# Local attention with a condition row: how the score products are collected, and the order of work around the second softmax

## The chip, the cores and the metric

The kernel runs on all 8 cores of one Trainium2 chip. The metric is the device time in microseconds (us) of the slowest core. Each core computes 512 of the 4 x 1024 tokens by itself; nothing passes between cores.

## The reference

```python
q = (x @ WQ_w + WQ_b).reshape(B, L, 16, 64)          # x: (4, 1024, 512)
k = (x @ WK_w + WK_b).reshape(B, L, 16, 64)
ak, av = cond @ WK_w + WK_b, cond @ WV_w + WV_b      # one row per batch
k_shift = stack([pad(k)[:, t:L + t] for t in range(3)], axis=3)
K = concatenate([ak, k_shift], axis=3)               # four taps
V = concatenate([av, k_shift], axis=3)
alphas = softmax(einsum('blhd,blhjd->blhj', q, K) / 8, axis=-1)
att = einsum('blhj,blhjd->blhd', alphas, V).reshape(B, L, 1024)
return x + att @ WO_w + WO_b
```

Every token attends to four keys: the condition row and its own, its left and its right neighbour. The softmax over the four runs in each of 16 heads.

## The kernel before

**Tiling.** A core works on two halves (h = 0, 1) of 256 tokens. The 1024 channels of queries and keys are cut into NC = 8 groups of 128 (c = 0 to 7), each holding 8 channels of every head; channels lie on partitions, tokens in the free dimension. Operands of matrix products are split into a high and a low part, and each product is three passes (high by high, high by low, low by high).

**A half, step by step.** For each c TensorE makes keys_of(h, c) and queries_of(h, c) in PSUM (L334). ScalarE copies the keys out less the condition's key (keys_out, L520). VectorE multiplies the queries with three shifted windows of the keys (score_terms, L619): 128 x 768 products. The sum over a head's channels is taken in two ways. The first `summed(h)` groups are added on VectorE (sum_scores, L628) and then given once to TensorE; the remaining ones go to TensorE one by one. collect_scores (L394) is that product with a 0/1 table; it adds into the logits of the softmax in PSUM, each collect being 8 matmul records. The number of groups added on VectorE is SUMMED = 7 in the first half (so two collects) and SECOND_SUMMED = 3 in the second (so six collects). The first collect of a half carries a fourth, zero tap and is 256 columns wide, the others 192.

**Softmax.** VectorE takes the peak (L663) and the shifted logits (L665) in logits_shifted(h), ScalarE the exponential (exp_of, L529), VectorE the norm and the weights (softmax_weights, L670 to L678), and TensorE spreads them from heads to channels (spread_weights, L405 and L407).

**Values and output.** Per c: value_terms (VectorE, L638), a sum over taps on GpSimd (pair_taps L792, add_value L799), or on VectorE for (1, 0) and (1, 7) (own_value, L645), att_hi (value_high, ScalarE, L535), att_lo (value_low, VectorE, L650). output_of(h, c, t) is then three matmuls of 512 columns (L429, L430, L433) into the output tile of tokens 128 t of half h. At the very end last_rows_of takes the last tile's c = 6, 7 in two column halves (L416 to L418), VectorE adds the residual (L685, L690), and the sync engine stores.

**Order.** Each engine runs a list written out by hand, in order; a wait holds everything behind it on that engine. TensorE's list mixes second-half projections, the first half's late collects, the spreads and the first half's outputs, so that something of the first half fills the second half's softmax. GpSimd also makes the low parts of the weights (L760), four condition products (L771), and two small tensors (L785, L786) that wait for ScalarE's condition sums (cond_sum, L524); ScalarE's list has those sums behind exp_of(0) and keys_out(1, 0).

**Buffers.** The score products rotate through four slots, n % 4 with n counted over both halves; slot 0 also takes the VectorE sum that is handed to the first collect. Two slots share memory with the token input. PSUM accumulators `score_sum` sit in the bank of the spread weights (h = 0) and in a logits bank (h = 1), which is why score_terms(1, 0) waits for the first softmax.

Of the kernel before, what the change touches and what calls it, by code (L numbers as in the profile page):

```python
# [47 lines left out]
NC = CH // P  # L48
# [5 lines left out]
TAPS = 3  # L54
# [5 lines left out]
S_SLOTS = 4  # L60
# [24 lines left out]
LAST_CS = (NC - 2, NC - 1)  # L85


SUMMED = 7
FIRST_COLLECTS = 1 + NC - SUMMED

SECOND_SUMMED = 3
SECOND_COLLECTS = 1 + NC - SECOND_SUMMED


POOL_COND = [4, 5, 6, 7]
# [6 lines left out]
def build(nc, xT, wts, cond_rows, bo_rows, biases_in, tables_in, out):  # L102
    with ExitStack() as ctx:
# [151 lines left out]
        def summed(h):  # L255

            return (SUMMED, SECOND_SUMMED)[h]

        def collected(h, c):
            return h * FIRST_COLLECTS + max(c - summed(h) + 2, 0)  # L260

        def raw_slot(item):
            n = ORDER[item]
# [62 lines left out]
        def _(pe):  # L326
# [54 lines left out]
            def collect_scores(h, c):  # L381
                n = SEQ[h, c]
                first = c == summed(h) - 1
                if first:

                    pe.wait_ge(tables_in_sb, 16)
                    pe.wait_ge(score_sum_ready, SUMMED - 1 + h * (SECOND_SUMMED - 1))
                    src = score_term[0]
                else:
                    pe.wait_ge(score_term_ready, n + 1)  # L390
                    src = score_term[n % S_SLOTS]
                taps = TAPS + 1 if first else TAPS
                for g in range(GROUPS):
                    mm = pe.matmul(logits[h][g * STRIP:(g + 1) * STRIP, 0:taps], collect[:, 0:STRIP], src[:, 0:taps, group(g)],  # L394
                                   start=first, stop=c == NC - 1)
                mm.then_inc(scores_collected, 1)
# [53 lines left out]
            pe.wait_ge(x_hi_ready, sum(X_PIECES))  # L450
            for c in range(NC):
                keys_of(1, c)
                if c == 0:
                    for cc in range(SUMMED - 1, NC):
                        collect_scores(0, cc)
                if c == 4:
                    collect_scores(1, SECOND_SUMMED - 1)
                if c == 7:
                    for cc in range(SECOND_SUMMED, NC - 1):
                        collect_scores(1, cc)  # L460
                if c == 2:
                    spread_weights(0)
                queries_of(1, c)

            for c in range(NC - 1):
                output_of(0, c, 0)
                if c == 1:
                    collect_scores(1, NC - 1)
            pe.wait_ge(score_term_ready, 2 * NC)
            output_of(0, 0, 1)  # L470
            output_of(0, 1, 1)
            spread_weights(1)
            output_of(0, NC - 1, 0)
            for c in range(2, NC - 2):
                output_of(0, c, 1)

            pe.wait_ge(k_ready, 2 * NC)
# [14 lines left out]
        def _(act):  # L492
# [71 lines left out]
            for c in range(NC):  # L564
# [6 lines left out]
                for item in islice(ahead, 2 if c == 0 else 1):  # L571
                    weight_high(item)
            value_high(0, 5)
            value_high(0, 6)
            exp_of(1)
            value_high(0, 7)
            for c in range(NC):
                value_high(1, c)
# [2 lines left out]
        def _(dve):  # L581
# [19 lines left out]

            def score_terms(h, c):
                n = SEQ[h, c]
                dst = score_sum[h] if c == 0 else score_term[n % S_SLOTS][:, 0:TAPS]
                if h == 0 and c >= S_SLOTS + 1:

                    dve.wait_ge(score_sum_ready, c - S_SLOTS)
                if h == 1 and c == 0:

                    dve.wait_ge(group_alpha_ready, 1)  # L610
                if h == 1:

                    dve.wait_ge(score_sum_ready, SUMMED - 1 + min(max(c - S_SLOTS, 0), SECOND_SUMMED - 1))
                    dve.wait_ge(scores_collected, collected(h, c - S_SLOTS) if c > S_SLOTS else FIRST_COLLECTS + (c == S_SLOTS))
                dve.wait_ge(q_done, n + 1)
                dve.wait_ge(k_ready, n + 1)
                if n == 0:
                    dve.wait_ge(small_in, 16)
                dve.scalar_tensor_tensor(dst, each_tap(ps_q[n % 2][:, 0:HALF]),  # L619
                                         bq[:, c:c + 1], window(c, h), ALU.add, ALU.mult).then_inc(score_term_ready, 1)  # L620

            def sum_scores(h, c):

                dve.wait_ge(score_term_ready, SEQ[h, c] + 1)
                if c > 1:
                    dve.wait_ge(score_sum_ready, h * (SUMMED - 1) + c - 1)
                dst = score_term[0][:, 0:TAPS] if c == summed(h) - 1 else score_sum[h]
                dve.tensor_tensor(dst, score_sum[h], score_term[c % S_SLOTS][:, 0:TAPS],  # L628
                                  ALU.add).then_inc(score_sum_ready, 1)

            def value_terms(h, c):
# [98 lines left out]
                value_low(0, c - 2)  # L730
            value_terms(0, 7)
            score_terms(1, 7)
            value_low(0, 5)
            logits_shifted(1)
            value_low(0, 6)
            softmax_weights(1)
            value_low(0, 7)
            value_terms(1, 0)
            value_terms(1, 1)
# [2 lines left out]
            for c in range(3, NC):  # L742
                value_low(1, c - 3)
                value_terms(1, c)
            own_value(1, NC - 1)
            for c in range(NC - 3, NC):
                value_low(1, c)
            for t in range(TILES - 1):
                add_residual(t).then_inc(out_ready, 1)
# [138 lines left out]
```

## Time and profile before

| what | value |
|---|---|
| median of 3 runs | 89.15 us (88.94 to 89.22) |
| profiled execution, its own time | 88.63 us |
| its span (slowest core, 5) | 86.9 us; cores from 85.9 to 86.9 us |
| granted TensorE clock, means of the cores | 0.997 to 1.000 |
| TensorE busy | 81.3 us, 94% of the span |
| VectorE busy | 65.0 us, 75% |
| GpSimd busy | 59.7 us, 69% |
| ScalarE busy | 38.6 us, 44% |
| HBM read, written | 11.93 MB, 1.05 MB |

All profile times are us from the start of the span of the slowest core, in one profiled execution. PE is TensorE, DVE VectorE, ACT ScalarE, POOL GpSimd. A row of a timeline gives start, duration, engine, source line, the tile written and the tiles read, and in brackets idle time and what ended it. Neighbouring instructions of VectorE overlap by a few hundredths of a microsecond up to 0.1, so that spacing is a little under duration; a matmul's duration includes its drain, so spacing counts for TensorE too.

### The profile page before, as it was taken

The page shows a single profiled execution, that of the slowest core. Times are in us where ns is not written, and L with a number is a line of the kernel's source. Part 1 is how long each engine was busy: PE and PEld are TensorE (multiplying, and loading weights), DVE is VectorE, ACT ScalarE, POOL GpSimd, SP SyncE. Part 2 cuts the span into 40 slices and gives each one's busy share as a digit, 9 for nine tenths or more (in the row PEclk, how much of TensorE's full clock was granted, in tenths as well). Part 3 has the DMA queues.
Part 4 walks back from the last instruction along what each step waited for, and adds up shares of the span by engine and source line. Part 5 has one row for each costly group of instructions (what it writes and reads, how often), then busy time and mean ns, then how long its engine had stood idle before and what let it go on. Part 6 is the DMA issues. An engine that isn't in the chain of part 4 may idle for free.

```text
span 86.9 us, 1573 instructions; the slowest of 8 cores (85.9 to 86.9 us)
## 1 busy us (share of the span) xinstructions
PE 81.3 (94%) x578; PEld 71.2 (82%) x578; DVE 65.0 (75%) x96; ACT 38.6 (44%) x94; POOL 59.7 (69%) x64
## 2 busy tenths in 40 slices
PE   5997799999999999999999999999999999998970
PEld 4774699999999997999997999886888856785860
DVE  2063344587659886977999999997973999999880
ACT  6422986744977170998064266312500042334000
POOL 0000399999989999439999999999950389994000
PEclk9999999999999999999999999999999999999998
DMA  2989999899989765397864000000008970000075
GB/s 26 288 146 284 285 285 336 220 283 216 274 220 381 221 249 142 109 279 188 251 226 125 6 0 0 0 8 0 4 8 129 197 142 8 0 0 0 25 281 177
DMA packets 7447, 13.07 MB, mean 150 GB/s; under 512 B 912, under 2 KB 1296, under 8 KB 7440
## 3 DMA queue, kind: packets, MB, share of 16 engines
q1 hardware_dynamic: 6912, 11.93, 47.8%
q0 software_dynamic: 528, 1.05, 7.1%
q8 instruction: 4, 0.07, 0.4%
q14 instruction: 3, 0.02, 0.1%
HBM read 11.93 MB, written 1.05 MB: 149 GB/s over the span
## 4 chain that ended last, share of the span: by engine, by line
PE 70%; DVE 15%; DMA 8%; issue 2%; SPq 1%; ACT 0%
PE ps_k L334 27%; PE ps_q L334 26%; DMA x_raw<-in_xT 8%; DVE wk_lo L650 5%; DVE value_terms_apart L638 5%; PE ps_o L394 4%; DVE value L645 2%; DVE x_raw L638 2%; PE ps_o L429 2%; PE ps_o L433 2%; PE ps_o L430 2%; PE ps_k L433 1%; PE ps_s L407 1%; SPq L295 1%; PE ps_s L405 1%
## 5 line engine op out<-in xcount | busy, mean ns | idle before, releaser
L760 POOL TENSOR_TENSOR wk_lo<-raw,wk_hi 128x512 fp32r<-128x512 f32 x7 | 9.1, 1298 | 10.1 <-ACT wk_hi L496 10.1
L638 DVE SCALAR_TENSOR_TENSOR value_terms_apart<-keys,key_to_value,ps_s 128x768 f32<-128x768 f32 x12 | 12.0, 1004 | 1.7 <-PE ps_s L407 1.7
L792 POOL TENSOR_TENSOR pair_value<-value_terms_apart 128x256 f32<-128x256 f32 x11 | 9.5, 863 | 4.8 <-DVE value_terms_apart L638 4.7
L619 DVE SCALAR_TENSOR_TENSOR score_terms_apart<-ps_q,biases,keys 128x768 f32<-128x768 f32 x8 | 8.1, 1014 | 4.7 <-PE ps_q L334 3.5
L520 ACT ACTIVATE keys<-ps_k,neg_cond_key 128x257 f32<-128x257 f32 (+1 forms) x16 | 7.6, 474 | 8.5 <-PE ps_k L334 8.5
L334 PE MATMUL ps_k<-x_hi,wk_hi 128*128 128x258 f32 (+1 forms) x64 | 10.8, 287 | 0.6 <-ACT x_hi L503 0.6
L334 PE MATMUL ps_q<-x_hi,wq_hi 128*128 128x256 f32 x64 | 10.8, 288 | 0.4 <-ACT wq_hi L496 0.4
L334 PE MATMUL ps_k<-x_lo,wk_hi 128*128 128x258 f32 (+1 forms) x64 | 10.9, 287 | 0.0
L334 PE MATMUL ps_k<-x_hi,wk_lo 128*128 128x258 f32 (+1 forms) x64 | 10.5, 283 | 0.2 <-DVE wk_lo L593 0.2
L334 PE MATMUL ps_q<-x_hi,wq_lo 128*128 128x256 f32 x64 | 10.5, 284 | 0.0
L334 PE MATMUL ps_q<-x_lo,wq_hi 128*128 128x256 f32 x64 | 10.4, 281 | 0.0
L760 POOL TENSOR_TENSOR wo_lo<-raw,wo_hi 128x512 fp32r<-128x512 f32 x8 | 10.3, 1296 | 0.1
L334 PEld LDWEIGHTS ps_q<-x_hi,wq_hi 128*128 128x128 f32 x64 | 8.7, 189 | 1.9 <-issue 1.0
L535 ACT ACTIVATE wk_hi<-value,cond_value_biased 128x256 fp32r<-128x256 f32 x8 | 4.1, 509 | 13.0 <-POOL value L799 6.8
L334 PEld LDWEIGHTS ps_k<-x_hi,wk_hi 128*128 128x128 f32 x64 | 8.9, 189 | 1.0 <-ACT x_hi L503 0.8
L799 POOL TENSOR_TENSOR value<-pair_value,value_terms_apart 128x256 f32<-128x256 f32 x11 | 8.6, 782 | 1.4
L334 PEld LDWEIGHTS ps_k<-x_lo,wk_hi 128*128 128x128 f32 x64 | 9.1, 190 | 0.2 <-DVE x_lo L599 0.2
L334 PEld LDWEIGHTS ps_k<-x_hi,wk_lo 128*128 128x128 f32 x64 | 8.8, 190 | 0.4 <-DVE wk_lo L593 0.4
L760 POOL TENSOR_TENSOR wq_lo<-raw,wq_hi 128x512 fp32r<-128x512 f32 x7 | 9.1, 1296 | 0.0
L334 PEld LDWEIGHTS ps_q<-x_hi,wq_lo 128*128 128x128 f32 x64 | 8.8, 189 | 0.2 <-DVE wq_lo L593 0.2
L334 PEld LDWEIGHTS ps_q<-x_lo,wq_hi 128*128 128x128 f32 x64 | 8.9, 189 | 0.0
L433 PE MATMUL ps_k<-wo_hi,wk_lo 128*128 128x512 f32 x14 | 5.9, 420 | 0.5 <-DVE wk_lo L650 0.4
(103 smaller groups left out, 166.7 us busy)
## 6 DMA issues: line engine op xcount, KB each, us to landing
raw<-in_wk SPq DMA_DIRECT2D x8, 256.0 KB, 5.3
raw<-in_wq SPq DMA_DIRECT2D x8, 256.0 KB, 5.4
raw<-in_wv SPq DMA_DIRECT2D x8, 256.0 KB, 5.6
raw<-in_wo SPq DMA_DIRECT2D x8, 256.0 KB, 4.1
x_raw<-in_xT SPq DMA_DIRECT2D x4, 264.0 KB, 6.3
raw<-in_x SPq DMA_DIRECT2D x4, 256.0 KB, 3.8
raw<-in_bo POOLq DMA_DIRECT2D x1, 1024.0 KB, 9.9
out<-raw SPq DMA_DIRECT2D x3, 256.0 KB, 2.2
```

The source lines that it names most:

```text
L334: mm = pe.matmul(dst, stat[a](k), mov[b](k), start=(a, b, k) == (0, 0, 0), stop=(a, b, k) == (1, 0, KC - 1))
L394: mm = pe.matmul(logits[h][g * STRIP:(g + 1) * STRIP, 0:taps], collect[:, 0:STRIP], src[:, 0:taps, group(g)], start=first, stop=c == NC - 1)
L429: pe.matmul(dst, hi, w_hi["o"][:, c, :], start=c == 0, stop=False)
L433: mm = pe.matmul(dst, lo, w_hi["o"][:, c, :], start=False, stop=c == NC - 1)
L520: act.activation(dst, src, ACT.Identity, bias=neg_cond_key[:, c:c + 1]).then_inc(k_ready, 1)
L535: act.activation(att_hi[h][:, c, :], value[:, SEQ[h, c] % VALS, :], ACT.Identity, bias=cond_value_biased[:, c:c + 1]).then_inc(att_hi_read ...
L619: dve.scalar_tensor_tensor(dst, each_tap(ps_q[n % 2][:, 0:HALF]), bq[:, c:c + 1], window(c, h), ALU.add, ALU.mult).then_inc(score_term_rea ...
L638: dve.scalar_tensor_tensor(value_term[n % V_SLOTS], window(c, h), key_to_value[:, c:c + 1], alpha, ALU.add, ALU.mult).then_inc(value_term_ ...
L650: dve.scalar_tensor_tensor(att_lo[h][:, c, :], value[:, SEQ[h, c] % VALS, :], cond_value_biased[:, c:c + 1], att_hi[h][:, c, :].bitcast(F3 ...
L760: pool.tensor_tensor(w_lo[w][:, c, :], raw_slot(item), w_hi[w][:, c, :].bitcast(F32), ALU.subtract).then_inc(w_low_pool, 1)
L792: pool.tensor_tensor(pair_value[:, n % PAIRS, :], own[:, 0, :], own[:, 1, :], ALU.add).then_inc(pair_ready, 1)
L799: pool.tensor_tensor(value[:, seq % VALS, :], pair_value[:, n % PAIRS, :], value_term[seq % V_SLOTS][:, 2, :], ALU.add).then_inc(pool_valu ...
```

## The change

Three things are changed together.

- **First half.** SUMMED becomes 8: VectorE also adds the eighth product (one more sum_scores), and TensorE collects once, behind queries_of(1, 0) instead of twice ahead of it.
- **Second half, slots and collects.** The products of the second half get a table of slots (0, 1, 2, 3, 1, 2, 0, 3), so that a slot freed by a VectorE sum is taken again first. The waits of score_terms follow it. The six collects move from 1 + 4 + 1 (behind keys_of(1, 4), behind keys_of(1, 7), behind the second output) to 3 + 3 (behind keys_of(1, 6), behind the first output).
- **Second softmax.** Two outputs of the first half, (0, 6, 0) and (0, 1, 1), move from ahead of spread_weights(1) to behind it. On VectorE logits_shifted(1) and softmax_weights(1) each move ahead of one value_low, on ScalarE exp_of(1) ahead of one value_high. At the end value_low(1, 5) moves ahead of own_value(1, 7).

```diff
--- before.py
+++ after.py
@@ -85,11 +85,12 @@
 LAST_CS = (NC - 2, NC - 1)
 
 
-SUMMED = 7
+SUMMED = NC
 FIRST_COLLECTS = 1 + NC - SUMMED
 
 SECOND_SUMMED = 3
 SECOND_COLLECTS = 1 + NC - SECOND_SUMMED
+SECOND_SLOTS = (0, 1, 2, 3, 1, 2, 0, 3)
 
 
 POOL_COND = [4, 5, 6, 7]
@@ -256,8 +257,9 @@
 
             return (SUMMED, SECOND_SUMMED)[h]
 
-        def collected(h, c):
-            return h * FIRST_COLLECTS + max(c - summed(h) + 2, 0)
+        def score_slot(h, c):
+
+            return score_term[SECOND_SLOTS[c] if h else c % S_SLOTS]
 
         def raw_slot(item):
             n = ORDER[item]
@@ -388,7 +390,7 @@
                     src = score_term[0]
                 else:
                     pe.wait_ge(score_term_ready, n + 1)
-                    src = score_term[n % S_SLOTS]
+                    src = score_slot(h, c)
                 taps = TAPS + 1 if first else TAPS
                 for g in range(GROUPS):
                     mm = pe.matmul(logits[h][g * STRIP:(g + 1) * STRIP, 0:taps], collect[:, 0:STRIP], src[:, 0:taps, group(g)],
@@ -450,28 +452,26 @@
             pe.wait_ge(x_hi_ready, sum(X_PIECES))
             for c in range(NC):
                 keys_of(1, c)
-                if c == 0:
-                    for cc in range(SUMMED - 1, NC):
-                        collect_scores(0, cc)
-                if c == 4:
-                    collect_scores(1, SECOND_SUMMED - 1)
-                if c == 7:
-                    for cc in range(SECOND_SUMMED, NC - 1):
+                if c == 6:
+                    for cc in range(SECOND_SUMMED - 1, 5):
                         collect_scores(1, cc)
                 if c == 2:
                     spread_weights(0)
                 queries_of(1, c)
-
-            for c in range(NC - 1):
+                if c == 0:
+                    collect_scores(0, NC - 1)
+
+            for c in range(NC - 2):
                 output_of(0, c, 0)
-                if c == 1:
-                    collect_scores(1, NC - 1)
+                if c == 0:
+                    for cc in range(5, NC):
+                        collect_scores(1, cc)
             pe.wait_ge(score_term_ready, 2 * NC)
             output_of(0, 0, 1)
-            output_of(0, 1, 1)
             spread_weights(1)
-            output_of(0, NC - 1, 0)
-            for c in range(2, NC - 2):
+            for c in range(NC - 2, NC):
+                output_of(0, c, 0)
+            for c in range(1, NC - 2):
                 output_of(0, c, 1)
 
             pe.wait_ge(k_ready, 2 * NC)
@@ -571,8 +571,8 @@
                 for item in islice(ahead, 2 if c == 0 else 1):
                     weight_high(item)
             value_high(0, 5)
+            exp_of(1)
             value_high(0, 6)
-            exp_of(1)
             value_high(0, 7)
             for c in range(NC):
                 value_high(1, c)
@@ -601,7 +601,7 @@
 
             def score_terms(h, c):
                 n = SEQ[h, c]
-                dst = score_sum[h] if c == 0 else score_term[n % S_SLOTS][:, 0:TAPS]
+                dst = score_sum[h] if c == 0 else score_slot(h, c)[:, 0:TAPS]
                 if h == 0 and c >= S_SLOTS + 1:
 
                     dve.wait_ge(score_sum_ready, c - S_SLOTS)
@@ -610,8 +610,8 @@
                     dve.wait_ge(group_alpha_ready, 1)
                 if h == 1:
 
-                    dve.wait_ge(score_sum_ready, SUMMED - 1 + min(max(c - S_SLOTS, 0), SECOND_SUMMED - 1))
-                    dve.wait_ge(scores_collected, collected(h, c - S_SLOTS) if c > S_SLOTS else FIRST_COLLECTS + (c == S_SLOTS))
+                    dve.wait_ge(scores_collected, FIRST_COLLECTS + max(c - (NC - 3), 0))
+                    dve.wait_ge(score_sum_ready, SUMMED - 1 + (SECOND_SUMMED - 1 if c > SECOND_SUMMED else 0))
                 dve.wait_ge(q_done, n + 1)
                 dve.wait_ge(k_ready, n + 1)
                 if n == 0:
@@ -625,7 +625,7 @@
                 if c > 1:
                     dve.wait_ge(score_sum_ready, h * (SUMMED - 1) + c - 1)
                 dst = score_term[0][:, 0:TAPS] if c == summed(h) - 1 else score_sum[h]
-                dve.tensor_tensor(dst, score_sum[h], score_term[c % S_SLOTS][:, 0:TAPS],
+                dve.tensor_tensor(dst, score_sum[h], score_slot(h, c)[:, 0:TAPS],
                                   ALU.add).then_inc(score_sum_ready, 1)
 
             def value_terms(h, c):
@@ -730,10 +730,10 @@
                 value_low(0, c - 2)
             value_terms(0, 7)
             score_terms(1, 7)
+            logits_shifted(1)
             value_low(0, 5)
-            logits_shifted(1)
+            softmax_weights(1)
             value_low(0, 6)
-            softmax_weights(1)
             value_low(0, 7)
             value_terms(1, 0)
             value_terms(1, 1)
@@ -742,8 +742,9 @@
             for c in range(3, NC):
                 value_low(1, c - 3)
                 value_terms(1, c)
+            value_low(1, NC - 3)
             own_value(1, NC - 1)
-            for c in range(NC - 3, NC):
+            for c in range(NC - 2, NC):
                 value_low(1, c)
             for t in range(TILES - 1):
                 add_residual(t).then_inc(out_ready, 1)
```

## Rows read from the trace of the kernel before

**Rows 1.** One stretch of the table by stages, core 5: us, busy of each engine, granted TensorE clock, DMA share, GB/s.

```profile
58.00:67.00 9.00, 9.00 (x53) 7.20 (x52) 6.45 (x13) 1.95 (x4) 5.61 (x7) 1.00 0.20 30
```

**Rows 2.** The chain that ended last, in order of time: start us, us, what.

```profile
32.94 0.89 PE ps_o L394 x16
33.84 1.62 PE ps_q L334 x12
...
43.52 1.43 PE ps_q L334 x12
...
46.38 0.57 PE ps_o L394 x8
...
55.70 1.44 PE ps_o L394 x32
...
58.76 0.23 PE ps_o L429
...
60.15 0.46 PE ps_o L394 x8
60.62 0.43 PE ps_o L429
```

**Rows 3.** VectorE in order of time, first softmax: start us, us, what, idle before.

```profile
29.80 0.96 DVE L628 TENSOR_TENSOR first_score_term<-ps_s,score_terms_apart 128x768 f32<-128x768 f32 x1
...
31.62 1.02 DVE L619 SCALAR_TENSOR_TENSOR x_raw<-ps_q,biases,keys 128x768 f32<-128x768 f32 x1 [0.26 <-issue]
...
33.90 0.42 DVE L663 TENSOR_REDUCE peak<-ps_o 128x64 f32<-128x256 f32 x1 [0.67 <-PE ps_o L394]
...
39.58 1.02 DVE L619 SCALAR_TENSOR_TENSOR score_terms_apart<-ps_q,biases,keys 128x768 f32<-128x768 f32 x1 [0.89 <-ACT keys L520]
```

**Rows 4.** GpSimd in order of time, where it waits in the first softmax.

```profile
38.18 0.20 POOL L785 TENSOR_TENSOR key_to_value<-cond_key,cond_value 128x8 f32<-128x8 f32 x1 [2.36 <-ACT raw L524]
```

**Rows 5.** VectorE in order of time, around the second softmax.

```profile
54.22 0.48 DVE L650 SCALAR_TENSOR_TENSOR att_lo<-value,cond_value_biased,att_hi 128x256 fp32r<-128x256 f32 x1
...
56.74 0.94 DVE L650 SCALAR_TENSOR_TENSOR att_lo<-value,cond_value_biased,att_hi 128x256 fp32r<-128x256 f32 x1 [0.20 <-ACT att_hi L535]
57.60 1.00 DVE L638 SCALAR_TENSOR_TENSOR x_raw<-keys,key_to_value,ps_s 128x768 f32<-128x768 f32 x1
58.97 1.02 DVE L619 SCALAR_TENSOR_TENSOR x_raw<-ps_q,biases,keys 128x768 f32<-128x768 f32 x1 [0.36 <-PE ps_q L334]
...
60.68 0.43 DVE L663 TENSOR_REDUCE peak<-ps_o 128x64 f32<-128x256 f32 x1 [0.31 <-PE ps_o L394]
...
63.95 0.42 DVE L678 SCALAR_TENSOR_TENSOR group_alpha<-whole_alpha,tables,ps_o 128x192 fp32r<-128x192 f32 x1
```

**Rows 6.** The same view of core 2, one row.

```profile
53.29 1.05 DVE L650 SCALAR_TENSOR_TENSOR att_lo<-value,cond_value_biased,att_hi 128x256 fp32r<-128x256 f32 x1
```

**Rows 7.** TensorE in order of time, after the second spread.

```profile
66.28 0.48 PE L429 MATMUL ps_o<-wo_hi,att_hi 128*128 128x512 f32 x1
...
67.06 0.40 PE L429 MATMUL ps_q<-wo_hi,att_hi 128*128 128x512 f32 x1
...
69.12 0.39 PE L429 MATMUL ps_q<-wo_hi,att_hi 128*128 128x512 f32 x1
...
70.06 0.47 PE L429 MATMUL ps_k<-wo_hi,wk_hi 128*128 128x512 f32 x1
...
82.56 0.28 PE L416 MATMUL ps_k<-wo_hi,wk_hi 128*128 128x256 f32 x1
```

**Rows 8.** VectorE in order of time, the end.

```profile
78.68 1.03 DVE L645 TENSOR_REDUCE value<-x_raw 128x256 f32<-128x768 f32 x1
79.64 1.26 DVE L650 SCALAR_TENSOR_TENSOR wk_lo<-value,cond_value_biased,wk_hi 128x256 fp32r<-128x256 f32 x3
...
82.76 1.47 DVE L685 TENSOR_TENSOR raw<-ps_k,raw 128x512 f32<-128x512 f32 x3 [0.67 <-PE ps_k L433]
84.27 0.42 DVE L690 TENSOR_TENSOR raw<-ps_q,raw 128x256 f32<-128x256 f32 x1
```

## The prediction, made before the changed kernel was run

> **What bounds the kernel now.** I read the busy shares first, then the chain that ended last, then each engine's timeline. From the ninth microsecond on, TensorE has nearly no gap: in the stretch around the second softmax it is busy 9.00 of 9.00 us [rows 1], and the chain is TensorE's own list up to the second spread [rows 2]. So up to there the time of any step is the sum of what stands ahead of it in TensorE's list, plus what TensorE waits for. From the spread on, the chain runs over VectorE (values of the second half), with TensorE beside it: it would take an output of three matmuls every 0.69 us ((69.12 - 67.06) / 3 [rows 7]), but has 1.5 us of holes between 70.06 and 82.56: 12.50 us for 16 outputs, which are 11.0 us of work. Another 0.25 us lies ahead of 70.06: five outputs from 66.28 take 0.78 + 4 x 0.69 and end at 69.81 [rows 7]. TensorE and VectorE are about equally long there, so both ends must be worked out.
>
> VectorE has little room too. Between the first softmax and the last score product it waits 0.89 us for ScalarE's keys near the start [rows 3], 0.24 and 0.20 us for att_hi (the second in [rows 5]), and 0.36 us for the last queries [rows 5]. GpSimd's value sums begin behind key_to_value, which waited 2.36 us for ScalarE's condition sums [rows 4]; those stand behind exp_of(0) in ScalarE's list.
>
> **Part 1, one collect in the first half.** TensorE from 32.94 on: before, the two collects take 0.89 and queries_of(1, 0) 1.62, the 0.19 above the usual 1.43 being the price of starting again after a collect [rows 2]. After: queries at once, 1.43; a single collect of the four-tap form, 0.57 [rows 2]; 0.19 for the restart behind it. That is 1.43 + 0.57 + 0.19 = 2.19 against 0.89 + 1.62 = 2.51, a saving of **0.32 us**. The added sum on VectorE costs 0.96 [rows 3]; it starts behind the product of 31.62 and ends at about 33.6, ahead of TensorE at 34.37, so the collect does not wait. But the first softmax does: before, the peak starts at 33.90, just behind a collect that ends at 33.83; after, the collect ends at 32.94 + 1.43 + 0.57 = 34.94 and the peak starts at 35.00. It is **1.10 us late**.
>
> Who else is late? On VectorE everything behind it: the softmax, score_terms(1, 0). On ScalarE exp_of(0), and queued behind it keys_out(1, 0), the four condition sums and keys_out(1, 1), so the 0.89 wait [rows 3] does not absorb it, as its releaser moves along. On GpSimd key_to_value [rows 4] and the value sums, so the two small att_hi waits do not absorb it either. SyncE's loads of the output weights wait for VectorE's and ScalarE's use of the slots and go out 1.0 to 1.1 us later; they have several us before use, as their low parts on GpSimd are late by the same amount. TensorE does not wait: each query group needs the product of two groups before; score_terms(1, 2), late by 1.1, ends near 44.5 and queries_of(1, 4) starts at 45.9.
>
> **Part 2, collects at other places.** The collect at 46.38 and its restart go: 0.57 + 0.19 = 0.76. The four collects of 55.70 (1.44) become three ahead of queries_of(1, 6), one of the wider form. A lone narrow collect takes 0.46 and further ones (1.44 - 0.46) / 3 = 0.33 each [rows 2], so three take 0.57 + 0.66 = 1.23: 0.21 less. The third needs score_terms(1, 4), which ends near 51.8, when TensorE is just at the first. Query group 7 then ends at 58.76 - 0.32 - 0.76 - 0.21 = 57.47. One output (0.69) leads to 58.16, two more collects (0.46 + 0.33) to 58.95.
>
> Now comes the new wait. The last collect needs score_terms(1, 7). Before, VectorE could have started it at 58.60 and waited 0.36 for the queries [rows 5]; after, the queries are ready at 57.47, and VectorE comes at 58.55 + 1.10 = 59.65 and ends at 60.67. TensorE stands from 58.95 to 60.78: **1.8 us of idle time**. Behind it in TensorE's queue are the outputs, the spread, everything. The last collect ends 0.63 behind the product (before: 59.99 to 60.62 [rows 2, 5]), so at 61.30.
>
> **Part 3, the second spread.** Before, from 60.62 to the end of the spread at 66.28 stand seven outputs and the spread, 5.66 us; after, six outputs: 5.66 - 0.69 = 4.97. The spread ends at 66.27: the same time. Its other operand: group_alpha ends 63.95 + 0.42 - 60.68 = 3.69 behind the peak [rows 5], after at 61.36 + 3.69 = 65.05, and TensorE is at the spread at 65.45, so it does not wait. The value_lows and exp that change places lie beside TensorE's outputs and cost nothing; the cover is 0.4 us.
>
> **Part 4, the tail.** TensorE has seven outputs, not five, from 66.27: 0.78 + 6 x 0.69 = 4.90, so it comes to the second half's outputs at 71.17, not 70.06. The two moved outputs fill holes: every att_lo is now there before TensorE needs it, so the 16 outputs take 11.0 us, to 82.16 against 82.56. TensorE's side of the end is **0.40 us earlier**. VectorE's side: value_low(1, 5) ahead of own_value(1, 7) runs beside GpSimd's last sum. Its price is bounded by a quick one, 0.48 at 54.22, and a slow one, 0.94 at 56.74 [rows 5]; I take the slow one, as GpSimd is adding at that moment. Started again behind it, own_value(1, 7) goes from 78.68 to about 79.4 and ends at 80.45; ScalarE's att_hi and the last value_low end near 81.5, not 80.90. The 0.67 us that VectorE waited in the residual additions [rows 8] takes this up, and the last addition starts near 84.05, not 84.27: **0.2 us earlier**. The later side decides: -0.2, and -0.4 if that value_low is quick.
>
> **Sum.** For TensorE's whole list: -0.32 in the first half; the same six collects of the second half with one restart fewer and better grouping, 3.04 before (0.57 + 1.44 + 0.46 + 3 x 0.19) against 2.86 (1.23 + 0.79 + 0.46 + 2 x 0.19), -0.18; +1.83 idle; -1.75 of holes: -0.42, which agrees with the -0.40 found step by step. VectorE's side allows only -0.2. I take -0.25. The profiled execution would take 88.63 - 0.25 = 88.4; its time is 0.52 below the median of the runs shown, so by the median 89.15 - 0.25 = **88.9 us**.
>
> **Rivals.**
>
> *A value_low turns slow on the way (ends slower).* Core 2 has value_low(0, 3) at 1.05 us [rows 6] where core 5 has 0.48 [rows 5]. Before, VectorE's 0.36 of room in front of the last score product swallowed nearly all of that; after, nothing does, as TensorE stands waiting for this product. One such place on the slowest core costs 0.4 to 0.5 and gives about +0.2 (89.35); two give +0.65 (89.8). It decides from 0.25 us on. For it: six of the eight value_lows of the first half lie ahead of or beside GpSimd work. Against it: both engines shift by the same 1.10, so they should meet as before. The Trainium skill, "SBUF — State Buffer", section "SBUF: two separate sides", says that VectorE with two SBUF inputs and GpSimd lock one port pair for a whole instruction, so the other stands still; the trace agrees, with two distinct durations, 0.48 and 0.94 to 1.05.
>
> *The lateness shrinks on the way.* A slow value_low (56.74 [rows 5]) meets a gap in GpSimd's list and turns quick, or a part of 1.10 is made up in the waits. Then the idle time of 1.8 falls by as much, and the softmax and the end with it: 0.45 us gives -0.7, 88.45 us; all of it would give -1.35, 87.8. Against it: every wait of VectorE in between is for an engine that is late too.
>
> *The clock falls.* The granted clock is 1.00, the 2.4 GHz level, in the stretch that would hold the idle 1.8 us [rows 1], with TensorE fully busy there. If it fell to the 1.2 GHz level for the six outputs behind the wait, each would take 0.69 us more: +4.1 us, 93.0 us; a single output so slowed already cancels the gain. The Trainium skill, "TensorE: Matmul & The Clock Gate", Part 1, says that an idle TensorE is put back to 1.2 GHz. No stretch of this trace that holds matmuls shows the lower level.
>
> *It does not do what it says.* If first-half collects and queries cost the same in either order, the 0.32 goes and the result is 0 to +0.1, 89.2.
>
> **How the numbers follow.** About 0.3% (0.27 us) is what a measurement of this kernel can tell from no change. Forecast as worked out: 0.50, own range 88.6 to 89.2, half of it beyond the 0.27, half within. A value_low slow in one place: 0.15, within; in two or more: 0.12, slower. Lateness shrinks: 0.15, faster. Clock: 0.05, slower. No saving from the collects: 0.03, within. So faster 0.25 + 0.15 = 0.40 and slower 0.17 from the cases; I move 0.05 of the within to slower for other late instructions, since the new wait has no cover: faster 0.40, same 0.38, slower 0.22. The range runs from 88.1 (about half way to a full recovery) to 89.8 (two slow value_lows); only the clock and the extremes of the two rivals are outside.
>
> **What the next profile would show.** Right: the first peak of core 5 is 1.1 us later; TensorE has one idle stretch of 1.8 us just ahead of the last collect, released by VectorE's product at about 60.7; the second spread ends where it did, near 66.3; TensorE shows no holes over 0.1 us from 71 to 82; the last product of the tail starts 0.4 us earlier and the last addition 0.2. Wrong: an idle stretch much under 1.8 (the lateness was absorbed, so Part 1's queue argument fails); group_alpha as the releaser of the spread (Part 3's cover of 0.4 gone); holes in front of att_lo matmuls in the tail (Part 4); granted clock under 1.00. The sign hangs on one difference: 1.75 us of holes filled and 0.5 us of collects saved against 1.83 us of idle time that follows VectorE's lateness one to one.

## The result and the profile after

| | before | changed |
|---|---|---|
| median, same session | 88.99 us (6 runs, 88.56 to 89.22) | 90.25 us (6 runs, 89.59 to 92.12) |
| ratio to before, 95% interval | | 1.0126 (1.0074 to 1.0178) |
| profiled execution, span of its slowest core | 88.63, 86.9 | 89.59, 87.8 |

The change makes the kernel 1.3% slower; 0.3% faster was forecast (88.9 us, range up to 89.8). The ratio is taken over fast executions alone: of the changed kernel's six it leaves out 90.00, 91.35 and 92.12 us, where one die was slower as a whole or the time stood more than 1.5% above the shortest. Yet the profiled execution shows nearly everything that was forecast. First rows of its core table, and then VectorE of core 7 (start us, us, what, idle before). Core 7 began its dense work 1.14 us later than core 5 did before: its fourth score product starts at 21.16, before it was at 20.02. All readings below are taken from that product.

```profile
core 0: 86.4 us, clock 0.997
core 4: 86.2 us, clock 1.000
core 5: 87.3 us, clock 1.000
core 7: 87.8 us, clock 1.000
```

```profile
21.16 1.02 DVE L619 SCALAR_TENSOR_TENSOR x_raw<-ps_q,biases,keys 128x768 f32<-128x768 f32 x1 [0.87 <-PE ps_q L336]
...
33.82 0.96 DVE L628 TENSOR_TENSOR first_score_term<-ps_s,x_raw 128x768 f32<-128x768 f32 x1
...
36.15 0.42 DVE L663 TENSOR_REDUCE peak<-ps_o 128x64 f32<-128x256 f32 x1 [0.77 <-PE ps_o L396]
...
58.99 0.94 DVE L650 SCALAR_TENSOR_TENSOR att_lo<-value,cond_value_biased,att_hi 128x256 fp32r<-128x256 f32 x1 [0.21 <-ACT att_hi L535]
...
60.78 1.00 DVE L619 SCALAR_TENSOR_TENSOR x_raw<-ps_q,biases,keys 128x768 f32<-128x768 f32 x1
...
62.44 0.43 DVE L663 TENSOR_REDUCE peak<-ps_o 128x64 f32<-128x256 f32 x1 [0.65 <-PE ps_o L396]
...
65.75 0.41 DVE L678 SCALAR_TENSOR_TENSOR group_alpha<-whole_alpha,tables,ps_o 128x192 fp32r<-128x192 f32 x1
...
79.66 0.92 DVE L650 SCALAR_TENSOR_TENSOR wk_lo<-value,cond_value_biased,wk_hi 128x256 fp32r<-128x256 f32 x1
...
85.10 0.42 DVE L690 TENSOR_TENSOR raw<-ps_q,raw 128x256 f32<-128x256 f32 x1
```

Against [rows 3, 5, 8]: the first peak comes 14.99 us behind the fourth product, not 13.88; the last product at 39.62, not 38.95, and without a wait; the last addition at 63.94, not 64.25 (all counted from the fourth product). TensorE of the same core:

```profile
59.60 0.51 PE L396 MATMUL ps_o<-first_score_term,tables 128*32 128x192 f32 x8
61.84 0.53 PE L396 MATMUL ps_o<-x_raw,tables 128*32 128x192 f32 x8 [1.73 <-DVE x_raw L619]
...
66.54 0.56 PE L407 MATMUL ps_s<-group_alpha,spread 128*128 128x128 f32 x4
...
72.25 0.39 PE L431 MATMUL ps_k<-wo_hi,wk_hi 128*128 128x512 f32 x1
...
83.14 0.28 PE L418 MATMUL ps_k<-wo_hi,wk_hi 128*128 128x256 f32 x1
```

There is the new wait, 1.73 us ahead of the last collect, released by VectorE's last product; on the eight cores it takes 1.56 to 1.73 us. The 16 outputs of the tail take 83.14 - 72.25 = 10.89 us, where they took 12.50 [rows 7]. So the body of a core, from the fourth score product to the last addition, is shorter: 63.75 to 63.94 us on the eight cores, before 64.25 to 64.29. This execution lost its time at the start, where a weight came late to core 7 (ScalarE's row). Why is open; starts differ in the other kernels too.

```profile
11.14 0.63 ACT L496 ACTIVATE wk_hi<-raw 128x512 fp32r<-128x512 f32 x1 [2.62 <-DMA raw<-in_wk]
```

The other five executions are longer still, and each of them has from one to four cores with a mean granted clock of 0.981 or less (13 of 48 cores in all six), whose spans are 88.1 us in the median, where the others have 86.3. The profiled execution has none. That was the lead.

### The profile page after: what moved, and what is told of

The parts are those of the page before. It is cut to its first block, busy times and chain, and to the rows that moved or that the text cites. A ratio compares the mean times of both kernels' runs of the same rounds, so it can differ in the third digit from the quotient of the medians.

```text
span 87.8 us, 1559 instructions; the slowest of 8 cores (85.6 to 87.8 us)
## 1 busy us (share of the span) xinstructions
PE 79.9 (91%) x570; PEld 71.5 (81%) x570; DVE 66.1 (75%) x97; ACT 38.5 (44%) x94; POOL 59.2 (67%) x64
## 3 DMA queue, kind: packets, MB, share of 16 engines
q0 software_dynamic: 528, 1.05, 6.7%
HBM read 11.93 MB, written 1.05 MB: 148 GB/s over the span
## 4 chain that ended last, share of the span: by engine, by line
PE 33%; DVE 23%; POOL 16%; DMA 11%; ACT 7%; issue 6%; SPq 1%; DVEq 0%; POOLq 0%
PE ps_q L336 13%; PE ps_k L336 12%; DVE value_terms_apart L638 7%; DMA raw<-in_wk 6%; POOL wo_lo L761 6%; DVE wk_lo L650 5%; DMA x_raw<-in_xT 5%; POOL pair_value L793 5%; POOL value L800 5%; ACT raw L524 3%; DVE x_raw L638 3%; DVE raw L685 2%; DVE value L645 2%; PE ps_o L431 2%; POOL wk_lo L761 1%
## 5 line engine op out<-in xcount | busy, mean ns | idle before, releaser
L535 ACT ACTIVATE att_hi<-value,cond_value_biased 128x256 fp32r<-128x256 f32 x8 | 4.1, 509 | 9.9 <-POOL value L800 9.9
```

The costliest lines, as they stand in the source:

```text
L535: act.activation(att_hi[h][:, c, :], value[:, SEQ[h, c] % VALS, :], ACT.Identity, bias=cond_value_biased[:, c:c + 1]).then_inc(att_hi_read ...
```

## The experiments

The theories: (1) being idle ahead of the last collect brings TensorE's clock down on some cores, and the slowest core sets the time; (2) the late start is the loss; (3) the falls come by chance, with any kernel. "Low" below is a core with a mean granted clock under 0.99.

**The changed kernel again.** No edit.

> The changed kernel once more, unchanged, for the clock and span of each core in many executions. In its profile every core's body, from the fourth score product to the last addition, is 63.75 to 63.94 us, against 64.25 to 64.29 us before, so the slower time can't come from the order of work with a full clock. Theory 1 (clock): TensorE's idle 1.73 us ahead of the last collect lets the granted clock fall on some cores in most executions; such cores have a mean clock near 0.981 and are 1.5 to 2.2 us longer. It expects at least half of the executions to have such a core, and 1.0 to 1.5% slower than the kernel before. Theory 2 (start): the loads of the second key weight arrive late on some core (11.1 us in the profile of core 7, 8.8 to 9.5 us on others) and this, by whatever way, is what is slower; it expects clocks near 1.00 and spread spans. Theory 3 (chance): neither is tied to the change, and more executions give 0.3 to 0.4% faster.

Measured: 1.010 (1.004 to 1.016), 21 of 48 cores low, with at least two in every execution. This time low cores are in the profiled execution, and the loss can be read. The table by stages (us, PE, PEld, DVE, ACT, POOL busy, then TensorE's granted clock, DMA share, GB/s), core 7 first:

```profile
core 7: 88.1 us, clock 0.981
...
59.00:61.00 2.00, 0.42 (x8) 0.16 (x8) 1.53 (x2) 0.51 (x1) 1.71 (x4) 1.00 0.00 0
61.00:62.00 1.00, 1.00 (x7) 0.76 (x4) 0.78 (x3) 0.00 (x0) 1.00 (x2) 0.63 0.03 8
62.00:65.00 3.00, 3.00 (x9) 2.39 (x8) 2.90 (x8) 1.32 (x3) 2.47 (x3) 0.55 0.00 0
65.00:66.00 1.00, 1.00 (x6) 0.80 (x5) 0.68 (x2) 0.00 (x0) 0.07 (x1) 1.00 0.14 23
```

Core 0 of the same execution, with the same idle stretch:

```profile
core 0: 86.7 us, clock 1.000
...
59.00:61.00 2.00, 0.45 (x8) 0.16 (x8) 1.49 (x2) 0.51 (x1) 1.71 (x4) 1.00 0.00 0
62.00:65.00 3.00, 3.00 (x14) 2.45 (x14) 2.90 (x8) 1.33 (x3) 2.20 (x3) 1.00 0.01 3
```

And TensorE's rows of core 7 behind the wait:

```profile
60.58 0.53 PE L396 MATMUL ps_o<-x_raw,tables 128*32 128x192 f32 x8 [1.74 <-DVE x_raw L619]
61.04 0.63 PE L431 MATMUL ps_o<-wo_hi,att_hi 128*128 128x512 f32 x1
61.47 0.63 PE L432 MATMUL ps_o<-wo_lo,att_hi 128*128 128x512 f32 x1
...
64.80 0.40 PE L431 MATMUL ps_o<-wo_hi,att_hi 128*128 128x512 f32 x1
65.03 0.40 PE L432 MATMUL ps_o<-wo_lo,att_hi 128*128 128x512 f32 x1
```

Behind the wait the clock is at half, the 1.2 GHz level: a matmul of 512 columns every 0.43 us instead of 0.23, until about 64.7. Low cores have a body of 65.50 to 65.52 us, the others 63.92 to 63.96: 1.57 us for a core on which it falls. Theory 2 is not needed: starts differ here too, and the slowest core is a low one. The length of the idle stretch does not tell which cores fall: it is 1.72 to 1.76 us on all eight, and three fall. What decides between them is not shown.

**The kernel before again.** No edit.

> The kernel before as a run of its own, so that the clock and span of each of its cores are seen. Theory 1: all clocks 0.99 or more in nearly all executions, ratio 1.00. Theory 2: spans as even as 85.9 to 86.9 us, starts no later than 10 us. Theory 3: as many cores at 0.981 as in the changed kernel.

Measured: 1.000 (0.996 to 1.004), 4 of 96 cores low, in 3 of 12 executions, so falls occur without the change, but far less often. Over all executions of the kernel before that ran beside these kernels, on chips that hold the full clock elsewhere, 20 of 664 cores are low (3%); of the changed kernel, 55 of 144 (38%). Theory 3 fails on that. Nearly all low cores of both kernels have a mean clock of 0.977 to 0.981.

**No idle time: more outputs first.**

```diff
-                if c == 0:
+                if c == 3:
                     for cc in range(5, NC):
                         collect_scores(1, cc)
...
-            output_of(0, 0, 1)
+            for c in range(3):
+                output_of(0, c, 1)
             spread_weights(1)
```

> The changed kernel with the last three collects behind four outputs, not one, and two more outputs ahead of the second spread, so that TensorE has work while VectorE makes the last product. Everything else, VectorE's list too, stays. TensorE: 57.47 + 4 x 0.69 + 0.79 = 61.0, behind the product's end at 60.7, so no idle ahead of the last collect; five outputs then reach to 65.3, behind group_alpha at 65.1. The spread ends near 66.3 as before, the tail has up to 1.5 us of short holes again. Theory 1 expects all clocks 0.99 or more and a time 0 to 0.4% faster than the kernel before. Theories 2 and 3 expect the same clocks and the same time as the changed kernel.

Measured: 0.996 (0.993 to 1.000), 1 of 96 cores low. Theory 1's numbers. No core of the profiled execution is idle ahead of the last collect.

**The last product earlier.**

```diff
                 value_terms(0, c)
+                if c == 6:
+                    score_terms(1, 7)
                 value_low(0, c - 2)
-            value_terms(0, 7)
-            score_terms(1, 7)
             logits_shifted(1)
+            value_terms(0, 7)
             value_low(0, 5)
```

> The changed kernel with VectorE's last score product one value_low and one value_terms earlier (its queries are done at 57.5, VectorE comes to it at 59.6), value_terms(0, 7) going behind the shifted logits. The product ends near 58.6, TensorE comes to the last collect at 58.95: no idle there. The second peak 1.6 to 1.8 us earlier, group_alpha at 64.0 to 64.4, the spread ends near 65.0, the body of each core 1.2 to 1.8 us shorter than with the changed kernel. Theory 1: clocks 0.99 or more, 1.5 to 2.3% faster than the kernel before. Theories 2 and 3: the same shorter body, but late starts or clocks of 0.981 as often as in the changed kernel, so 0 to 0.7% faster.

Measured: 0.993 (0.989 to 0.997), less than expected. The body is 62.9 to 63.5 us on six cores, 0.4 to 1.0 shorter than with the changed kernel, not 1.2 to 1.8: TensorE now waits for the weights, which this row of core 5 shows.

```profile
66.63 0.64 PE L407 MATMUL ps_s<-group_alpha,spread 128*128 128x128 f32 x4 [0.71 <-DVE group_alpha L678]
```

And 19 of 96 cores are low, in 7 of 12 executions, where theory 1 expected clocks of 0.99 or more. Twelve of them are near 0.96. The profiled execution holds three low cores, of two kinds. Two of them, cores 6 and 7, are held lower from about 69.6 us to the end, with TensorE fully busy. Core 7:

```profile
68.00:80.00 12.00, 12.00 (x48) 9.98 (x47) 11.81 (x16) 4.08 (x8) 8.82 (x11) 0.84 0.33 59
```

The third, core 5, falls at its start, where a weight comes late (TensorE's timeline, then a row of the table by stages):

```profile
11.89 1.11 PE L336 MATMUL ps_k<-x_hi,wk_hi 128*128 128x258 f32 x4 [1.91 <-ACT wk_hi L496]
...
12.00:15.00 3.00, 3.00 (x15) 3.00 (x16) 1.03 (x1) 2.38 (x9) 3.00 (x3) 0.51 0.87 253
```

So an idle stretch of this size brings the clock to half at another place of the program too, with other work in front and behind. It can also be where the low cores of the kernel before come from: 12 of its 20 have spans of 89.0 us or more, longer than the fall alone explains (its other cores have 86.3 to 87.0 us in the median, and 1.57 us more is at most 88.6), so something else, such as a late start, made them longer too. But no kept trace of that kernel holds one, so this is not shown; nor is what the other low cores here are.

**One part alone, and the idle time varied, first time.** These four ran on a chip whose cores are held to a granted clock of 0.82 to 0.87 between 20 and 40 us, on all cores of the four profiled executions. Each mean clock is under 0.97 there, those of the kernel before as well (0.923 to 0.968), so low cores can't be counted; only ratios are used. The first half's part alone:

```diff
-SUMMED = 7
+SUMMED = NC
...
-                if c == 0:
-                    for cc in range(SUMMED - 1, NC):
-                        collect_scores(0, cc)
...
                 queries_of(1, c)
+                if c == 0:
+                    collect_scores(0, NC - 1)
```

> The kernel before with the first part of the change alone: eight products summed on VectorE, one collect behind the first queries of the second half; slots, other collects and orders as before. The first peak should be 1.1 us late and the last product end at 60.7 instead of 60.0. TensorE comes to the last collect at 60.15 - 0.32 = 59.8 and would be idle 0.9 us; nothing else is moved, so the second spread and the tail are 0.6 to 0.7 us late: body 64.8 to 65.0 us against 64.28. Theory 1 (an idle TensorE ahead of the last collect brings the clock down): fewer low cores than in the changed kernel, between 4% and 25%, 0.7 to 1.5% slower than before. Theory 3 (the clock falls whatever the order): clocks as in the kernel before, 0.7% slower.

The second half's part alone (the changed kernel with these lines back):

```diff
-SUMMED = NC
+SUMMED = 7
...
+                if c == 0:
+                    for cc in range(SUMMED - 1, NC):
+                        collect_scores(0, cc)
...
-                if c == 0:
-                    collect_scores(0, NC - 1)
```

> The changed kernel with the first half put back: seven products summed, two collects ahead of the queries. VectorE and GpSimd are then not late: the last product can start at 58.6 and end at 59.6, TensorE comes to the last collect at 59.3: idle 0.4 us instead of 1.73. Collect ends 60.2, group_alpha 64.0, TensorE at the spread at 64.4, the spread ends near 65.2, about 1.1 us earlier than in both kernels: body 62.9 to 63.3 us against 64.28 before and 63.93 changed. Theory 1: low cores as rare as before (1 to 5%), 1.1 to 1.5% faster than before. Theory 3: as many low cores as in the changed kernel.

The last three collects behind two outputs (`if c == 1` for `if c == 0`):

> The changed kernel with the last three collects behind the second output instead of the first: the same work and the same last product at 60.7, but TensorE idle ahead of it 1.73 - 0.69 = 1.05 us. The body stays within 0.2 us of 63.93, or is up to 0.4 us shorter. Theory 1: low cores clearly fewer than the 27 to 44% of the changed kernel, more than or equal to the 3 to 4% of the kernel before. Theory 3: no change in the share of low cores.

The last three collects ahead of all outputs (the loop over 5 to 7 ahead of the outputs' loop):

> The changed kernel with the last three collects ahead of all outputs: TensorE idle 1.73 + 0.69 = 2.4 us ahead of the last one, spread about 0.6 us later, body 64.2 to 64.6 us at full clock. Theory 1: low cores more often than in the changed kernel (50 to 80%), each 1.6 us longer in the stretch behind the wait; 1.5 to 2.5% slower than before. Theory 3: 27 to 44% as before.

Measured, in this order: 1.005 (1.001 to 1.008), 0.995 (0.990 to 1.000), 0.996 (0.993 to 0.999), 1.013 (1.005 to 1.022). The direction is theory 1's, but the clocks are no evidence. Nor is the idle time what it was meant to be: in the profiled execution of the last of the four TensorE is idle 1.26 to 1.97 us ahead of the last collect, not 2.4, and no core falls to half behind it. So all four were run again on a chip without that.

**The changed kernel as their measure.** No edit.

> The changed kernel once more, as the measure for the three runs beside it on the same chip. Theory 1: a fall of the mean granted clock by about 0.019 on a quarter to a half of the cores, 1.0 to 1.3% slower than before. Theory 3 (the falls come with any kernel): as the kernel before.

Measured: 1.011 (1.007 to 1.015), 21 of 48 cores low.

**The idle time filled with useless matmuls.** This kernel adds seven matmuls whose result a later output overwrites; it leaves nothing out.

```diff
-                    for cc in range(5, NC):
+                    for cc in range(5, NC - 1):
                         collect_scores(1, cc)
+                    pe.wait_ge(k_ready, 2 * NC - 1)
+                    for _ in range(7):
+                        pe.matmul(ps_o[2][:], att_hi[0][:, 0, 0:P], w_hi["o"][:, 0, :], start=True, stop=True)
+                    collect_scores(1, NC - 1)
```

> The changed kernel with seven more matmuls of 512 columns, whose result is overwritten by a later output, between the sixth and the last collect. They take 7 x 0.23 = 1.6 us, where TensorE was idle 1.73 us; all else, and all waits, stay where they are, so at full clock the body is 63.9 to 64.1 us as in the changed kernel. Theory 1 (being idle there is what brings the clock down): the falls go, as rare as in the kernel before, and the time is 0.2 to 0.4% under that of the kernel before. Rival: what stands behind the wait (collect and outputs in another order) or the late start of a core makes the loss; then this kernel is as slow as the changed kernel, 1.0 to 1.3%.

Measured: 0.994 (0.991 to 0.997), 0 of 72 cores low. Core 1 of the profiled execution:

```profile
59.38 1.88 PE L471 MATMUL ps_k<-wo_hi,att_hi 128*128 128x512 f32 x7
61.19 0.53 PE L396 MATMUL ps_o<-x_raw,tables 128*32 128x192 f32 x8
```

The last collect comes no earlier against the last product; the body is 63.93 to 63.96 us on seven cores, as on the cores of the changed kernel that keep the clock, and 64.36 on core 6. Nothing but the idle time is gone, and with it 1.7% of the time (0.994 / 1.011). This shows theory 1: it is not the new order or a late start that makes these 1.7%, but TensorE being idle.

**The idle time varied, second time.**

> The last three collects behind the second output: TensorE idle 1.05 us. The first time it ran on a chip that held all cores at a lower clock between 20 and 40 us and was 0.4% faster than the kernel before. Theory 1 with a cost that grows with the idle time: low cores rarer than in the changed kernel, 0.3 to 0.5% faster than before. If any idle stretch will do: as many low cores as in the changed kernel.

Measured: 0.994 (0.991 to 0.997), 0 of 80 cores low.

```profile
60.59 0.53 PE L396 MATMUL ps_o<-x_raw,tables 128*32 128x192 f32 x8 [1.04 <-DVE x_raw L619]
```

> The last three collects ahead of all outputs: TensorE idle 2.4 us. The first time 1.3% slower than before, of which the order of work explains 0.3%. Theory 1: low cores more often than in the changed kernel, more than half of them, 1.7 to 2.5% slower than before. Theory 3: as the kernel before plus 0.3%.

Measured: 1.021 (1.015 to 1.027), 32 of 48 cores low, all eight in the profiled execution. Its core 1:

```profile
59.00:62.00 3.00, 0.76 (x9) 0.46 (x10) 2.34 (x4) 0.51 (x1) 2.71 (x5) 1.00 0.00 0
62.00:63.00 1.00, 1.00 (x5) 0.78 (x4) 0.97 (x3) 0.25 (x1) 1.00 (x2) 0.93 0.03 8
63.00:66.00 3.00, 3.00 (x8) 2.30 (x7) 2.90 (x8) 1.08 (x3) 2.20 (x3) 0.50 0.00 0
...
61.24 0.53 PE L396 MATMUL ps_o<-x_raw,tables 128*32 128x192 f32 x8 [2.44 <-DVE x_raw L618]
```

The reader sees the order of things: idle up to 61.24, a collect and the first outputs at full clock, the fall about 1.6 us behind the end of the idle stretch. It lags, so the idle stretch itself shows 1.00. Together, with the idle time of the profiled executions; the other three rows ran beside 48 of the 144 cores of the changed kernel, of which 21 were low:

| TensorE idle ahead of the last collect, us | low cores |
|---|---|
| filled with useless matmuls (none; 0.34 on core 6) | 0 of 72 |
| 0.87 to 1.05 | 0 of 80 |
| 1.56 to 1.76 (the change) | 55 of 144 |
| 2.42 to 2.85 | 32 of 48 |

**The first half's part alone, again.**

> The first half's part alone. At full clock: TensorE idle 0.9 us ahead of the last collect, body 64.7 to 65.0 us against 64.28. Theory 1 as it stands after the runs with 1.05 us (no low core) and 1.73 us (about 4 in 10): no or hardly any low cores, so only the order of work counts: 0.5 to 0.9% slower than before. If it is the first half's change in itself that brings the clock down: a quarter or more of the cores low.

Measured: 1.007 (1.003 to 1.011), 4 of 96 cores low, body 64.9 on three cores and 65.3 on five. The size is as expected, but the idle time lies elsewhere than expected. TensorE of core 1:

```profile
57.58 0.53 PE L394 MATMUL ps_o<-score_terms_apart,tables 128*32 128x192 f32 x8 [0.88 <-DVE score_terms_apart L618]
...
61.30 0.53 PE L394 MATMUL ps_o<-x_raw,tables 128*32 128x192 f32 x8 [0.17 <-DVE x_raw L618]
```

It is split: 0.88 us ahead of a collect of the group of four, 0.17 ahead of the last (0.31 and 0.39 on the three cores with 64.9). Low cores are as rare as with the kernel before. As both waits together are no longer than 1.05 us, this does not show whether a long wait cut in two would spare the clock.

**The second half's part alone, again.**

> The second half's part alone. At full clock: TensorE idle about 0.4 us ahead of the last collect, body 62.9 to 63.3 us. Theory 1: no low cores, 1.1 to 1.5% faster than before. If the new order and collects are what brings the clock down: a quarter or more of the cores low and no gain.

Measured: 0.992 (0.988 to 0.995), no low core in 96, body 63.24 us (63.28 on one core). The gain is less than the 1.1 to 1.5% expected; TensorE is idle 0.72 us ahead of the last collect, not 0.4.

```profile
59.87 0.53 PE L396 MATMUL ps_o<-x_raw,tables 128*32 128x192 f32 x8 [0.72 <-DVE x_raw L620]
...
64.57 0.56 PE L407 MATMUL ps_s<-group_alpha,spread 128*128 128x128 f32 x4
```

**The second half's part with the last product earlier.** The edit is that of "The last product earlier", on the kernel just shown.

> The second half's part alone, with VectorE's last score product one value_low and one value_terms earlier, and value_terms(0, 7) behind the shifted logits. The product can start at 57.8 instead of 58.6, the last collect then waits for nothing, the second peak is 0.4 to 0.7 us earlier than with the second half's part alone; value_low(0, 5) and the sums on GpSimd may give back some of it. Body 62.4 to 63.2 us, no low cores by idle time, 1.3 to 2.0% faster than before. Rival: the tail's VectorE chain and GpSimd's sums keep the end where it was, and it equals the second half's part alone.

Measured: 0.987 (0.981 to 0.993), median 87.82 beside 89.20 for the kernel before, 1 of 48 cores low, body 62.87 us: the shortest body and the lowest median of all. As expected, the last collect waits for nothing. What is late next is group_alpha:

```profile
64.61 0.64 PE L407 MATMUL ps_s<-group_alpha,spread 128*128 128x128 f32 x4 [0.31 <-DVE group_alpha L679]
```

## Why the prediction was wrong

- **Part 1 held.** The first peak was forecast 1.10 us late and is 1.11 late; the wait for keys and the two waits for att_hi absorbed nothing (0.71, 0.25 and 0.21 us after, 0.89, 0.24 and 0.20 before, the difference in the first being a later score_terms(1, 0), which waits 0.21 us for group_alpha).
- **Part 2 held in what it worked out.** The last product 0.67 us late (forecast 0.68), TensorE idle for 1.73 us (forecast 1.83), in the forecast place.
- **Part 3 held.** Value terms behind the spread begin 0.07 us earlier than before (forecast 0.01), and group_alpha ends at 66.16, 0.38 ahead of the spread (forecast 0.4).
- **Part 4 held, with the gain forecast a little too small.** No holes in the tail, the slow value_low at 79.66 (0.92 us), the last addition 0.31 to 0.54 us earlier where 0.2 was forecast. (Its 0.78 + 6 x 0.69 is 4.92, not 4.90, which changes nothing.)
- **The step that failed is Part 2's price of the new wait**, and with it the likeliest case in "How the numbers follow". The wait was costed at its own length, TensorE's clock taken as 1.00 behind it. "The clock falls" stood among the rivals with 0.05 and a price of 4.1 us. Its mechanism was the right one and both its numbers were wrong. The price: the lower level covers eight matmuls of 512 columns (on core 7 of the second run the first eight behind the last collect), not 18, and costs 1.57 us. The chance: the argument for 1.00 was [rows 1], a stretch in which TensorE is 9.00 of 9.00 us busy. A row without idle time says nothing on a clock behind idle time. Among the rows that hold matmuls there was no better one: on core 5 the longest idle stretch from 10 us on is 0.42 us, on any core 0.80 (core 6, at 10.66). But the end of the trace of before shows the lower level without matmuls. On core 2 the last matmul ends at 83.24, and the clock falls near 85.4 (worked out from the mean of 0.68 in this row):

```profile
85.00:86.00 1.00, 0.00 (x0) 0.00 (x0) 0.00 (x0) 0.00 (x0) 0.00 (x0) 0.68 0.06 18
```

That is about 2.1 us of being idle, near the 1.83 us that the forecast put in the middle of the program; five of the eight cores show 1.00 to the end of their spans. So the trace of before spoke for a chance well above 0.05.
- **No chance was given for eight cores.** The forecast gives the fall one chance and does not say that any of eight cores can have it. At 38% per core, all eight keep the clock in (1 - 0.38)^8 = 2% of executions, if cores are independent; 17 of 18 executions had a low core. The profiled execution of the changed kernel was the one that had none.
- **In numbers:** with the idle time filled the kernel comes to 0.994 (0.991 to 0.997), where 0.997 was forecast; the clock adds 1.7%, and the slowest core decides.
- The rival of a slow value_low is real but small: it shows in single cores (core 6 of the filled kernel has its last product 40.04 us behind the fourth, the others 39.4 to 39.6), and does not set the result.

## What to carry to other kernels

A wait that makes TensorE idle can cost more than its length: here 1.04 us cost nothing beyond itself, 1.73 us brought the clock to half behind it on four cores in ten, and the slowest of eight cores pays nearly always. So when a sum of costs ends with a new idle stretch of that size, fill it with other work (even useless matmuls gave 1.7% back), shorten it, or move the work that it waits for. Where between 1.04 and 1.73 us the falls begin, and whether several short waits add up to one long one, no run here shows. And read the clocks of all cores in all executions, not only one profile: the profiled one can be the exception.

## What the runs showed of the hardware that was not expected

The fall mostly lags the idle stretch: on 16 low cores of the profiled executions the granted clock is 1.00 during it and drops 0.2 to 1.6 us behind its end, while TensorE is busy again (0.2 on core 5 at the start of "The last product earlier", 0.7 on core 7 of the changed kernel's second run, 1.6 on core 1 with 2.44 us idle). Behind the last matmul of the kernel before, on core 2, it drops while TensorE is still idle. The Trainium skill, "TensorE: Matmul & The Clock Gate", Part 1, says that an idle TensorE is put back to 1.2 GHz; the trace agrees, with matmuls 0.43 us apart instead of 0.23.

On one chip all cores were held to 0.82 to 0.87 between 20 and 40 us, and stretches of several kernels later on to 0.81. The Trainium skill, "TensorE: Matmul & The Clock Gate", Part 1, tells of a limit on current that takes the whole die to 13/16 of the clock when three of its cores run dense matmuls. The level of 0.81 agrees; the rest of the rule is not seen in these runs. In the profiled executions on other chips all eight cores run the same dense matmuls at 1.00 for nearly their whole span, and in that of "The last product earlier" cores 6 and 7 are at 0.81 from about 69.6 us on, while cores 4 and 5 of their die stay at 1.00. What sets it off was not tried. Whether it takes part of the gain of the denser kernels is open too: the second half's part alone was 0.995 (0.990 to 1.000) there and 0.992 (0.988 to 0.995) elsewhere.
